# Language-model tower on one core: the high part of a split sum is copied to a PSUM bank as well, and other chunks are split

## The chip, the cores and the metric

The kernel runs on one core of a Trainium2 chip. Time is the device time of one execution in microseconds (us). The engines are PE (TensorE), DVE (VectorE), ACT (ScalarE), POOL (GpSimd) and SP, which here only issues transfers.

## The reference

`x` holds 32 x 256 token ids. Each token takes a row of `pe` (1250 x 128); then come a retention layer and a feed-forward layer with 8 experts, each on a normalised input and added to the residual `h`. All is float32.

```python
h = pe[x]
h = h + attn(layernorm(h), W, b)
h = h + ffn(layernorm(h), Wg, W1, b1, W2, b2)

def ffn(x, Wg, W1, b1, W2, b2):
    probs = softmax(x @ Wg)
    top_p = top_k(probs, 2) / sum
    out = 0
    for i in range(2):
        w_in = x * top_p[..., i:i+1]
        hid = gelu(einsum('btd,edf->ebtf', w_in, W1) + b1)     # 8 experts x 512, exact gelu
        out = out + einsum('ebtf,efd->btd', hid, W2) + sum(b2)
    return out
```

Every expert runs for both gates, so the hidden layer has 8 x 512 = 4096 rows, taken as 32 chunks of 128. As both gates meet the same weights, `x @ W1` is computed once and scaled twice, and the two Gelu results are summed before `W2`.

## The kernel before

The 8192 tokens are worked through in 16 blocks of 512. In each block five engines walk over the same 32 chunks `c`, each in its own program order, with semaphores between them. The place in such a walk is called the engine's position `c`. Blocks follow each other without a break, so PE's position 33 of a block is position 1 of the next. For each chunk:

- PE, `hidden(c)` (L837): `x @ W1` of the chunk into one of four z banks, `z[c % 4]`, as three float32r matmuls (`passes`, L760 to L762: high x high, low x high, high x low). It waits until DVE has freed the bank, that is for `scale(c - 4)`.
- DVE, `scale(c)` (L636, instruction in L650): one multiplication of 128 x 1024 reads the z bank against both rows of gates (`gate_all`, which the trace shows as `w_raw`) and writes two slots of `ring` in SBUF.
- ACT, `gelus(c)` (L461): Gelu of both slots in place.
- POOL, `add(c)` (L369): the sum of the two, 128 x 512, in SBUF; it counts up `s_ok`.
- PE, `mix(c)` (L842), at PE's position c + 8: the sum times `W2` of the chunk, accumulated in the bank `acc`. It counts up `mixed`.

`mix` of most chunks is one float32 matmul (L855, two instructions in the trace). In eight chunks of a block, the split chunks (`SPLIT_CHUNKS`, L60), it is three float32r matmuls instead. These need the sum as a high and a low part:

- ACT, `s_high(c)` (L464, instruction in L429) at ACT's position c + 2: rounds the sum into one of two buffers `s_hi`. The buffer must be free, so it waits until `mix` of the split chunk before last is done (`mixed`).
- DVE, `s_low(c)` (L631, instruction in L562) at DVE's position c + 4, behind `scale(c + 4)`: the sum less its high part into `s_lo`.

Split chunks are 0, 4, ..., 28. The high and low parts of `W2` for the eight are made once at the start, in one instruction each (`w2_hi`, `w2_lo`).

Between the chunks the engines do the front of the next block (attention, normalisation, gates) at fixed positions given by hand:

```python
POOL_AT = {"ids": 1, "gather": (2, 4, 6, 8), "rstd": 12, "exp": 20}
DVE_AT = {"att0": 5, "att1": 6, "att2": 7, "out": 10, "h_mid": 11, "stats": 12, "moments": 13,
          "x_lo": 19, "top": 21, "gate": 23}
ACT_AT = {"q": 0, "k": 1, "yT": 7, "norm": 14, "x_hi": 17, "gate_rows": 24}
PE_AT = {"q": 1, "k": 2, "scores0": 5, "scores1": 6, "yT": 10, "attended": 11, "xT": 19, "logits": 22,
         "gate_rows": 26}
```

All of this uses the last two of the eight PSUM banks, `even` and `odd`: q's transposes, one half of the scores, `y` turned back (`yT`) and `x` turned (`xT`) are in `even`; k's transposes, the other scores, the attention's output, the logits and the gates' rows are in `odd`. The subtraction for `x_lo` (L562 too) reads `even`.

Of the kernel before, what the change touches and what calls it, by code (L numbers as in the profile page):

```python
# [35 lines left out]
F32R = mybir.dt.float32r  # L36
# [9 lines left out]
TILES = BLK // P  # L46
SEQS = BLK // SEQ
EXPERTS = 8
CHUNKS = 32
# [7 lines left out]
PART_SLOTS = 8  # L57
SLOTS = SUM_SLOTS + PART_SLOTS
TAB_SLOTS = 10
SPLIT_CHUNKS = range(0, CHUNKS, 4)  # L60
SPLIT_BUFS = 2
HI_LAG, LO_LAG = 2, 4
SCORE_W = 3 * P
# [45 lines left out]
def build(nc, tok, pe, w_qkv, b_qkv, w_gate, w1, b1, w2, b2, between_d, within_d, ident_d, out, table_d, gate_d):  # L109
# [9 lines left out]
    with ctx:  # L119
# [5 lines left out]
        def sem(name):  # L125
            return ctx.enter_context(nc.semaphore(name))
# [68 lines left out]
        def sum_slot(c):  # L195

            return ring[:, PART_SLOTS + c % SUM_SLOTS, :]
# [51 lines left out]
        gate_out, gate_in = sem("gate_out"), sem("gate_in")  # L249

        z_ok, zs_ok, g_ok, s_ok = sem("z_ok"), sem("zs_ok"), sem("g_ok"), sem("s_ok")
        w2_hi_ok, w2_lo_ok, s_hi_ok, s_lo_ok = sem("w2_hi_ok"), sem("w2_lo_ok"), sem("s_hi_ok"), sem("s_lo_ok")
        mixed, yT_ok, y_psum, o_ok, stored = (sem(n) for n in ("mixed", "yT_ok", "y_psum", "o_ok", "stored"))

        def run_blocks(body_of):
# [16 lines left out]
        def tab_bank(j):  # L272

            return (z[3], acc[0], acc[1])[j % TAB_BANKS]

        block = ctx.enter_context(nc.Block())

# [147 lines left out]
        def _(act):  # L425
            b1_col = cols[:, ROW_B1:ROW_B2]

            def round_off(dst, src, done):
                act.activation(dst, src, ACT.Copy).then_inc(done, 1)  # L429
# [31 lines left out]
                act.activation(both_slots(c), both_slots(c), ACT.Gelu,  # L461
                               bias=b1_col[:, c:c + 1]).then_inc(g_ok, 1)

            def s_high(b, c):  # L464
                n = SPLIT_CHUNKS.index(c)
                if n >= SPLIT_BUFS:
                    act.wait_ge(mixed, b * CHUNKS + (SPLIT_CHUNKS[n - SPLIT_BUFS] + 1))
                elif not first(b):
                    act.wait_ge(mixed, (b - 1) * CHUNKS + (SPLIT_CHUNKS[-1] + 1))
                act.wait_ge(s_ok, b * CHUNKS + (c + 1))  # L470
                round_off(s_hi[:, n % SPLIT_BUFS, :], sum_slot(c), s_hi_ok)


            act.wait_ge(pool_consts, 5)
# [35 lines left out]
            x_high(0, 0)  # L510
            act.wait_ge(b2_twice_ok, 1)
            act.wait_ge(w2_in, 16)
            round_off(w2_hi[:], w2_sb[:, SPLIT_CHUNKS.start:SPLIT_CHUNKS.stop:SPLIT_CHUNKS.step, :], w2_hi_ok)
            for k in range(TOPK):
                copy(gate_all[:, 0, k, :], acc[k], first_gates_psum, k + 1, first_gates_ok)

            def body(b, par, rows_left=True, front_left=True):
                for c in range(CHUNKS):
                    gelus(b, c)
                    if c - HI_LAG in SPLIT_CHUNKS:  # L520
                        s_high(b, c - HI_LAG)
                    elif CHUNKS + c - HI_LAG in SPLIT_CHUNKS and not first(b):
                        s_high(b - 1, CHUNKS + c - HI_LAG)
                    if c == ACT_AT["yT"] and not first(b):
                        y_bias(b - 1, 1 - par)
                    if front_left and c == ACT_AT["norm"]:
                        normalise(b + 1, 1 - par)
                    if front_left and c == ACT_AT["x_hi"]:
                        x_high(b + 1, 1 - par)
                    if front_left and c == ACT_AT["gate_rows"]:  # L530
                        gate_rows_out(b + 1)
                    if front_left and c == ACT_AT["q"] + first(b):
                        copy(qT[:], even, q_psum, b + 2, q_ok)
                    if front_left and c == ACT_AT["k"] + first(b):
                        copy(kT[:], odd, k_psum, b + 2, k_ok)

            run_blocks((act, body))
            for c in range(CHUNKS - HI_LAG, CHUNKS):
                if c in SPLIT_CHUNKS:
                    s_high(blocks - 1, c)  # L540
            y_bias(blocks - 1, 1)

        @block.vector
        def _(dve):
# [85 lines left out]

            def s_low(b, c):  # L631
                n = SPLIT_CHUNKS.index(c)
                low(s_lo[:, n % SPLIT_BUFS, :], sum_slot(c), s_hi[:, n % SPLIT_BUFS, :], s_hi_ok,
                    b * len(SPLIT_CHUNKS) + (n + 1), s_lo_ok)

            def scale(b, par, c):  # L636
# [74 lines left out]
            w1_low(range(6, EXPERTS))  # L711
            await_logits(0)
            top_two(0)
            low(w2_lo[:], w2_sb[:, SPLIT_CHUNKS.start:SPLIT_CHUNKS.stop:SPLIT_CHUNKS.step, :], w2_hi[:], w2_hi_ok, 1, w2_lo_ok)
            gates(0)

            def body(b, par, rows_left=True, front_left=True):
                a, nxt = b + 1, 1 - par
                for c in range(CHUNKS):
                    if front_left and c == DVE_AT["moments"]:  # L720
                        await_statistics(a)
                    if front_left and c == DVE_AT["top"]:
                        await_logits(a)
                    scale(b, par, c)
                    if c - LO_LAG in SPLIT_CHUNKS:
                        s_low(b, c - LO_LAG)
                    elif CHUNKS + c - LO_LAG in SPLIT_CHUNKS and not first(b):
                        s_low(b - 1, CHUNKS + c - LO_LAG)
                    if c == DVE_AT["out"] and not first(b):
                        finish(b - 1, nxt)  # L730
                    if front_left and c == DVE_AT["att0"]:
                        att_seq(a, 0)
                    if front_left and c == DVE_AT["att1"]:
                        att_seq(a, 1)
                    if front_left and c == DVE_AT["att2"]:
                        att_norm(a)
                    if front_left and c == DVE_AT["h_mid"]:
                        residual(a, nxt)
                    if front_left and c == DVE_AT["stats"]:
                        statistics(a, nxt)  # L740
                    if front_left and c == DVE_AT["moments"]:
                        moments(moments_ok)
                    if front_left and c == DVE_AT["x_lo"]:
                        low(x_lo[:, nxt], even[:], x_hi[:, nxt], xT_ok, a + 1, x_lo_ok)
                    if front_left and c == DVE_AT["top"]:
                        top_two(a)
                    if front_left and c == DVE_AT["gate"]:
                        gates(a)

            run_blocks((dve, body))  # L750
            for c in range(CHUNKS - LO_LAG, CHUNKS):
                if c in SPLIT_CHUNKS:
                    s_low(blocks - 1, c)
            finish(blocks - 1, 1)

        @block.tensor
        def _(te):
# [84 lines left out]
            def mix(b, par, c):  # L842
                if c in SPLIT_CHUNKS:
                    n = SPLIT_CHUNKS.index(c)
                    te.wait_ge(s_lo_ok, b * len(SPLIT_CHUNKS) + (n + 1))
                else:
                    te.wait_ge(s_ok, b * CHUNKS + (c + 1))
# [67 lines left out]
            def body(b, par, rows_left=True, front_left=True):  # L915
                a, nxt = b + 1, 1 - par
                for c in range(CHUNKS):
# [2 lines left out]
                    hidden(b, par, c)  # L920
                    if c >= LAG:
                        if c == LAG and first(b):
                            te.wait_ge(w2_lo_ok, 1)
                        mix(b, par, c - LAG)
                    elif not first(b):
                        mix(b - 1, nxt, CHUNKS + c - LAG)
# [50 lines left out]
```

## Time and profile before

| | us |
|---|---|
| median of 3 runs | 932.52 |
| lowest and highest | 931.81, 932.52 |
| profiled execution | 931.66 |
| its span, first to last instruction | 929.8 |
| PE busy in the span | 897.7 (97%) |
| DVE busy | 882.5 (95%) |
| POOL busy | 794.8 (85%) |
| ACT busy | 709.6 (76%) |

The profiled execution lasted 1.86 us longer than its span. The mean granted clock of TensorE is 0.987 of full speed. Matmuls are pipelined and the ends of their records are modelled, so that PE's busy time overlaps from one matmul to the next; starts are the safer reading. A weight load (PEld) goes ahead of its matmul. Numbers in a block depend on the block's position: 16 blocks share the 929.8 us with a start of some 45 us.

### The profile page before, as it was taken

To read this page: it belongs to the slowest core of one execution; us is meant where nothing else is said; L and a number is where in the kernel's file an instruction comes from. 1 tells how busy PE (TensorE), PEld (TensorE's weight loads), DVE (VectorE), ACT (ScalarE), POOL (GpSimd) and SP (SyncE) were. 2 spreads that over 40 slices of the span, in tenths; PEclk is the share of its full clock that TensorE was granted. 3 is DMA by queue.
4 is the path that set the end of the run, shared out by engine and by line. 5 is a ranking of instruction groups with operands and counts; after the bars stand their busy time and mean duration, and the time that the engine had idled before them with its cause. 6 is when DMAs were issued, how large, how long until landed. Compare 5 with 4: busy or idle time off the path is not lost.

```text
span 929.8 us, 12936 instructions
## 1 busy us (share of the span) xinstructions
PE 897.7 (97%) x3502; PEld 606.4 (65%) x3502; DVE 882.5 (95%) x1261; ACT 709.6 (76%) x820; POOL 794.8 (85%) x703
## 2 busy tenths in 40 slices
PE   6688999999999999999999999999999999999998
PEld 5465666666666676666666666666766666666664
DVE  5789999999999999999999999999999999999995
ACT  2366868788786877878687887869788786888885
POOL 3477989989898998989899898989989898888985
PEclk9788999999999999999999999999999999999999
DMA  7720110201101010110101011010101101000000
GB/s 231 147 66 12 29 51 24 57 2 45 35 25 56 23 56 0 46 34 23 57 23 39 18 36 43 24 56 23 34 23 35 45 23 56 23 1 12 23 12 12
DMA packets 29140, 36.79 MB, mean 40 GB/s; under 512 B 10349, under 2 KB 20593, under 8 KB 29090
## 3 DMA queue, kind: packets, MB, share of 16 engines
q1 hardware_dynamic: 24162, 20.30, 7.6%
q0 software_dynamic: 4928, 15.99, 6.2%
q14 instruction: 39, 0.32, 0.1%
q8 instruction: 11, 0.18, 0.1%
HBM read 29.47 MB, written 6.82 MB: 39 GB/s over the span
## 4 chain that ended last, share of the span: by engine, by line
PE 51%; POOL 18%; DVE 16%; issue 12%; DMA 1%; DVEq 1%; POOLq 0%; ACT 0%
PE acc L855 20%; POOL ring L369 15%; DVE ring L650 8%; PE z L760 7%; PE z L762 7%; PE z L761 7%; DVE s_lo L562 2%; PE acc L762 2%; PE acc L761 2%; PE acc L760 2%; POOL rows L345 1%; PE even L767 1%; DVE stats L547 1%; DVE w_lo L562 1%; POOL rstd L353 1%
## 5 line engine op out<-in xcount | busy, mean ns | idle before, releaser
L369 POOL TENSOR_TENSOR ring<-ring 128x512 f32<-128x512 f32 x512 | 673.6, 1336 | 64.0 <-ACT ring L461 60.2
L461 ACT ACTIVATE ring<-ring,cols 128x1024 f32<-128x1024 f32 x512 | 576.3, 1146 | 175.3 <-DVE ring L650 172.7
L650 DVE TENSOR_TENSOR ring<-z,w_raw 128x1024 f32<-128x1024 f32 x512 | 601.6, 1211 | 16.7 <-PE z L762 7.9
L855 PE MATMUL acc<-ring,w_sb 128*128 128x512 f32 x768 | 393.2, 594 | 0.0
L760 PE MATMUL z<-x_hi,w_hi 128*128 128x512 f32 x512 | 314.3, 614 | 8.1 <-DVE ring L650 7.1
L762 PE MATMUL z<-x_hi,w_lo 128*128 128x512 f32 x512 | 204.0, 399 | 0.0
L761 PE MATMUL z<-x_lo,w_hi 128*128 128x512 f32 x512 | 203.4, 397 | 0.0
L562 DVE TENSOR_TENSOR s_lo<-ring,s_hi 128x512 fp32r<-128x512 f32 x128 | 168.8, 1319 | 0.6 <-ACT s_hi L429 0.5
L855 PEld LDWEIGHTS acc<-ring,w_sb 128*128 128x128 f32 x768 | 145.4, 189 | 35.7 <-issue 1.7
L760 PEld LDWEIGHTS z<-x_hi,w_hi 128*128 128x128 f32 x512 | 98.1, 192 | 86.3 <-issue 55.0
L761 PEld LDWEIGHTS z<-x_lo,w_hi 128*128 128x128 f32 x512 | 98.3, 192 | 62.9 <-issue 56.3
L762 PEld LDWEIGHTS z<-x_hi,w_lo 128*128 128x128 f32 x512 | 97.2, 190 | 22.9
L429 ACT ACTIVATE s_hi<-ring 128x512 fp32r<-128x512 f32 x128 | 78.8, 616 | 2.1 <-PE acc L762 2.0
L345 POOL DMA_INDIRECT rows<-row_q_k_v_by_id,ids_now x60 | 62.4, 1040 | 10.0 <-issue 7.5
L760 PE MATMUL acc<-s_hi,w_hi 128*128 128x512 f32 x128 | 51.1, 399 | 1.9 <-DVE s_lo L562 1.9
L762 PE MATMUL acc<-s_hi,w_lo 128*128 128x512 f32 x128 | 51.1, 399 | 0.0
L761 PE MATMUL acc<-s_lo,w_hi 128*128 128x512 f32 x128 | 50.9, 398 | 0.0
L438 ACT ACTIVATE xn<-h_mid,minus_shift,rstd 128x128 f32<-128x128 f32 x64 | 26.2, 480 | 5.5 <-POOL minus_shift L359 5.5
L760 PEld LDWEIGHTS acc<-s_hi,w_hi 128*128 128x128 f32 x128 | 24.0, 188 | 8.4 <-DVE s_lo L562 2.3
L761 PEld LDWEIGHTS acc<-s_lo,w_hi 128*128 128x128 f32 x128 | 24.1, 188 | 6.2 <-issue 0.5
L762 PEld LDWEIGHTS acc<-s_hi,w_lo 128*128 128x128 f32 x128 | 24.0, 187 | 5.4
L351 POOL TENSOR_TENSOR var_eps<-mean_var,eps 128x4 f32<-128x4 f32 x17 | 3.4, 202 | 25.5 <-DVE mean_var L558 25.5
(112 smaller groups left out, 556.1 us busy)
## 6 DMA issues: line engine op xcount, KB each, us to landing
w_raw<-gate_by_token SPq DMA_DIRECT2D x15, 512.0 KB, 3.7
out_h<-w_raw SPq DMA_DIRECT2D x16, 256.0 KB, 2.6
row_q_k_v_by_id<-ring SPq DMA_DIRECT2D x5, 448.0 KB
w_raw<-in_L_ffn_W SPq DMA_DIRECT2D x1, 2048.0 KB, 8.4
rows<-row_q_k_v_by_id,ids_now POOLq DMA_INDIRECT x60, 3.4
ring<-in_L_tok_pe SPq DMA_DIRECT2D x2, 280.0 KB
row_q_k_v_by_id<-ring SPq DMA_DIRECT2D x5, 52.0 KB
gate_by_token<-gate_rows SPq DMA_DIRECT2D x15, 4.0 KB
```

The costliest lines, as they stand in the source:

```text
L345: pool.indirect_dma_start(out=dst, out_offset=None, in_=table, in_offset=bass.IndirectOffsetOnAxis(ap=ids_now[:, t:t + 1], axis=0)).then_i ...
L353: pool.tensor_tensor(rstd[:], var_eps[:], minus_half[:, 0:TILES], ALU.pow).then_inc(rstd_ok, 1)
L369: pool.tensor_tensor(sum_slot(c), sum_slot(c), part_slot(c), ALU.add).then_inc(s_ok, 1)
L429: act.activation(dst, src, ACT.Copy).then_inc(done, 1)
L438: act.activation(xn[:, t, :], h_mid[:, par, t, :], ACT.Identity, bias=minus_shift[:, t:t + 1], scale=rstd[:, t:t + 1]).then_inc(normed, 1)
L461: act.activation(both_slots(c), both_slots(c), ACT.Gelu, bias=b1_col[:, c:c + 1]).then_inc(g_ok, 1)
L562: dve.tensor_tensor(dst, full, hi.bitcast(F32), ALU.subtract).then_inc(done, 1)
L650: dve.tensor_tensor(both_slots(c), both, gate_all[:, par], ALU.mult).then_inc(zs_ok, 1)
L760: te.matmul(psum, w_hi, m_hi, start=start, stop=False)
L761: te.matmul(psum, w_hi, m_lo, start=False, stop=False)
L762: return te.matmul(psum, w_lo, m_hi, start=False, stop=stop)
L855: mm = te.matmul(acc[par][:], w2_sb[:, c, :], sum_slot(c), **ends)
```

## The change

Split chunks become 10, 12, 18, 20, 22, 23, 24 and 25, eight as before. `s_high` now makes two copies on ACT: one into `s_hi` as before (for PE), and one of the same sum into the bank `even` or `odd` (`SPLIT_BANK`). `s_low` reads the second copy out of the bank instead of `s_hi`. Ahead of the copy to a bank ACT waits until the subtraction that read the bank last is done (`s_lo_ok`), and for four of the chunks until the last reader in the front is done with it (`BANK_FROM`). PE's `mix` of a split chunk waits for `s_hi` as well as for `s_lo`. As no split chunk lies in the last positions, the branches that ran `s_high` and `s_low` of a block in the next one fall away. `w2_hi` and `w2_lo` are made in three runs of chunks (10, 12; 18, 20, 22; 23, 24, 25).

```diff
-SPLIT_CHUNKS = range(0, CHUNKS, 4)
+SPLIT_BANK = {10: 0, 12: 1, 18: 0, 20: 0, 22: 0, 23: 1, 24: 0, 25: 1}
+SPLIT_CHUNKS = list(SPLIT_BANK)
+BANK_FROM = {10: "out", 12: "h_mid", 18: "x_lo", 23: "gate_rows"}
...
-            def s_high(b, c):
+            def await_bank(b, n, front_left):
+
+                banks = [SPLIT_BANK[k] for k in SPLIT_CHUNKS]
+                before = [k for k in range(n) if banks[k] == banks[n]]
+                if before:
+                    act.wait_ge(s_lo_ok, b * len(SPLIT_CHUNKS) + (before[-1] + 1))
+                if SPLIT_CHUNKS[n] in BANK_FROM:
+                    what = BANK_FROM[SPLIT_CHUNKS[n]]
+                    if what == "out" and first(b):
+                        act.wait_ge(att_ok, 2 * TILES)
+                    elif what == "out":
+                        act.wait_ge(o_ok, b)
+                    elif what == "h_mid" and front_left:
+                        act.wait_ge(h_mid_ok, b + 2)
+                    elif what == "x_lo" and front_left:
+                        act.wait_ge(x_lo_ok, b + 2)
+                    elif what == "gate_rows" and front_left:
+                        act.wait_ge(gate_rows_ok, b + 1)
+
+            def s_high(b, c, front_left):
                 n = SPLIT_CHUNKS.index(c)
                 if n >= SPLIT_BUFS:
                     act.wait_ge(mixed, b * CHUNKS + (SPLIT_CHUNKS[n - SPLIT_BUFS] + 1))
...
                 act.wait_ge(s_ok, b * CHUNKS + (c + 1))
                 round_off(s_hi[:, n % SPLIT_BUFS, :], sum_slot(c), s_hi_ok)
+                await_bank(b, n, front_left)
+                round_off((even, odd)[SPLIT_BANK[c]][:].bitcast(F32R), sum_slot(c), s_hi_copied)
...
-            round_off(w2_hi[:], w2_sb[:, SPLIT_CHUNKS.start:SPLIT_CHUNKS.stop:SPLIT_CHUNKS.step, :], w2_hi_ok)
+            for part, chunks in W2_RUNS:
+                round_off(w2_hi[:, part, :], w2_sb[:, chunks, :], w2_hi_ok)
...
                     if c - HI_LAG in SPLIT_CHUNKS:
-                        s_high(b, c - HI_LAG)
-                    elif CHUNKS + c - HI_LAG in SPLIT_CHUNKS and not first(b):
-                        s_high(b - 1, CHUNKS + c - HI_LAG)
+                        s_high(b, c - HI_LAG, front_left)
...
             def s_low(b, c):
                 n = SPLIT_CHUNKS.index(c)
-                low(s_lo[:, n % SPLIT_BUFS, :], sum_slot(c), s_hi[:, n % SPLIT_BUFS, :], s_hi_ok,
+                low(s_lo[:, n % SPLIT_BUFS, :], sum_slot(c), (even, odd)[SPLIT_BANK[c]][:], s_hi_copied,
                     b * len(SPLIT_CHUNKS) + (n + 1), s_lo_ok)
...
             def mix(b, par, c):
                 if c in SPLIT_CHUNKS:
                     n = SPLIT_CHUNKS.index(c)
+                    te.wait_ge(s_hi_ok, b * len(SPLIT_CHUNKS) + (n + 1))
                     te.wait_ge(s_lo_ok, b * len(SPLIT_CHUNKS) + (n + 1))
```

## Rows read from the trace of the kernel before

**Rows 1.** Busy time by engine in one block; columns: stretch, length, PE, PEld, DVE, ACT, POOL, granted clock, DMA share, GB/s.
```profile
401.06:455.73 54.67, 54.14 (x214) 36.43 (x214) 53.75 (x76) 43.59 (x51) 49.22 (x44) 1.00 0.12 34
```

**Rows 2.** Groups by line and shape; columns: form and count, busy us, mean ns, idle before.
```profile
L650 DVE TENSOR_TENSOR ring<-z,w_raw 128x1024 f32<-128x1024 f32 x512 | 601.6, 1211 | 16.7 <-PE z L762 7.9 <-ACT w_raw L433 4.2 <-DVE stats L547 2.2
...
L562 DVE TENSOR_TENSOR s_lo<-ring,s_hi 128x512 fp32r<-128x512 f32 x128 | 168.8, 1319 | 0.6 <-ACT s_hi L429 0.5
...
L562 DVE TENSOR_TENSOR x_lo<-even,x_hi 128x512 fp32r<-128x512 f32 x16 | 11.1, 691 | 3.6 <-ACT xT L444 3.6
...
L620 DVE TENSOR_TENSOR gate<-top_exp,odd 128x8 f32<-128x8 f32 x16 | 2.6, 162 | 0.5
```

**Rows 3.** Timeline of weight loads: first and last wait of this kind.
```profile
242.99 0.19 PEld L760 LDWEIGHTS z<-x_hi,w_hi 128*128 128x128 f32 x1 [0.83 <-DVE ring L650]
...
790.77 0.19 PEld L760 LDWEIGHTS z<-x_hi,w_hi 128*128 128x128 f32 x1 [0.87 <-DVE ring L650]
```

**Rows 4.** Timeline of PE: the transposes of `y_turn` at position 10 of three blocks.
```profile
123.76 0.60 PE L767 MATMUL even<-ident,w_raw 128*128 128x128 f32 x4
...
231.65 0.60 PE L767 MATMUL even<-ident,w_raw 128*128 128x128 f32 x4
...
341.23 0.60 PE L767 MATMUL even<-ident,w_raw 128*128 128x128 f32 x4
```

**Rows 5.** Timeline of PE at positions 15 to 17 of one block.
```profile
403.35 0.79 PE L760 MATMUL z<-x_hi,w_hi 128*128 128x512 f32 x1
...
404.90 0.79 PE L760 MATMUL z<-x_hi,w_hi 128*128 128x512 f32 x1
...
406.00 0.39 PE L760 MATMUL acc<-s_hi,w_hi 128*128 128x512 f32 x1
...
406.47 0.40 PE L762 MATMUL acc<-s_hi,w_lo 128*128 128x512 f32 x1
407.39 0.50 PE L760 MATMUL z<-x_hi,w_hi 128*128 128x512 f32 x1 [0.53 <-DVE ring L650]
```

**Rows 6.** Timeline of DVE: four multiplications in a row.
```profile
425.66 4.60 DVE L650 TENSOR_TENSOR ring<-z,w_raw 128x1024 f32<-128x1024 f32 x4
```

**Rows 7.** Timeline of ACT in one block.
```profile
409.82 0.61 ACT L429 ACTIVATE s_hi<-ring 128x512 fp32r<-128x512 f32 x1
410.34 1.64 ACT L438 ACTIVATE xn<-h_mid,minus_shift,rstd 128x128 f32<-128x128 f32 x4
411.88 3.22 ACT L461 ACTIVATE ring<-ring,cols 128x1024 f32<-128x1024 f32 x3
415.00 0.57 ACT L429 ACTIVATE x_hi<-even 128x512 fp32r<-128x512 f32 x1
...
449.11 0.67 ACT L450 ACTIVATE w_raw<-acc,b_twice 128x512 f32<-128x512 f32 x1
```

**Rows 8.** Block 0: timelines of DVE, POOL and PE, and one window.
```profile
71.87 3.59 DVE L562 TENSOR_TENSOR s_lo<-ring,s_hi 128x512 fp32r<-128x512 f32 x1
...
69.92 4.99 POOL L369 TENSOR_TENSOR ring<-ring 128x512 f32<-128x512 f32 x4
...
75.52 0.50 PE L760 MATMUL acc<-s_hi,w_hi 128*128 128x512 f32 x1 [1.88 <-DVE s_lo L562]
...
77.56 0.80 PE L760 MATMUL z<-x_hi,w_hi 128*128 128x512 f32 x1 [1.08 <-DVE ring L650]
78.16 0.63 PE L761 MATMUL z<-x_lo,w_hi 128*128 128x512 f32 x1
...
83.94 0.40 PE L761 MATMUL z<-x_lo,w_hi 128*128 128x512 f32 x1
...
77.00:80.00 3.00, 2.44 (x6) 1.64 (x6) 3.00 (x8) 2.21 (x3) 1.97 (x5) 0.50 0.00 0
```

**Rows 9.** Who waited for whom; columns: us in total, times, longest.
```profile
ACT s_hi L429 <- PE acc L762: 2.0, 2, 1.3
...
DVE odd L611 <- POOL top_exp L365: 1.2, 1, 1.2
```

More of the change, by code:

```diff
@@ L251, in build @@
         z_ok, zs_ok, g_ok, s_ok = sem("z_ok"), sem("zs_ok"), sem("g_ok"), sem("s_ok")
-        w2_hi_ok, w2_lo_ok, s_hi_ok, s_lo_ok = sem("w2_hi_ok"), sem("w2_lo_ok"), sem("s_hi_ok"), sem("s_lo_ok")
+        w2_hi_ok, w2_lo_ok, s_hi_ok, s_hi_copied, s_lo_ok = sem("w2_hi_ok"), sem("w2_lo_ok"), sem("s_hi_ok"), sem("s_hi_copied"), sem("s_lo_ok")
         mixed, yT_ok, y_psum, o_ok, stored = (sem(n) for n in ("mixed", "yT_ok", "y_psum", "o_ok", "stored"))
@@ L274, in tab_bank, with split_runs @@
             return (z[3], acc[0], acc[1])[j % TAB_BANKS]
+        def split_runs():
+            n = 0
+            while n < len(SPLIT_CHUNKS):
+                step = SPLIT_CHUNKS[n + 1] - SPLIT_CHUNKS[n] if n + 1 < len(SPLIT_CHUNKS) else 1
+                m = n + 1
+                while m < len(SPLIT_CHUNKS) and SPLIT_CHUNKS[m] - SPLIT_CHUNKS[m - 1] == step:
+                    m += 1
+                yield slice(n, m), slice(SPLIT_CHUNKS[n], SPLIT_CHUNKS[m - 1] + 1, step)
+                n = m
+        W2_RUNS = list(split_runs())
         block = ctx.enter_context(nc.Block())
@@ L537, in _ @@
             run_blocks((act, body))
-            for c in range(CHUNKS - HI_LAG, CHUNKS):
-                if c in SPLIT_CHUNKS:
-                    s_high(blocks - 1, c)
             y_bias(blocks - 1, 1)
@@ L713, in _ @@
             top_two(0)
-            low(w2_lo[:], w2_sb[:, SPLIT_CHUNKS.start:SPLIT_CHUNKS.stop:SPLIT_CHUNKS.step, :], w2_hi[:], w2_hi_ok, 1, w2_lo_ok)
+            for n, (part, chunks) in enumerate(W2_RUNS):
+                low(w2_lo[:, part, :], w2_sb[:, chunks, :], w2_hi[:, part, :], w2_hi_ok, n + 1, w2_lo_ok)
             gates(0)
@@ L726, in body @@
                         s_low(b, c - LO_LAG)
-                    elif CHUNKS + c - LO_LAG in SPLIT_CHUNKS and not first(b):
-                        s_low(b - 1, CHUNKS + c - LO_LAG)
                     if c == DVE_AT["out"] and not first(b):
@@ L750, in _ @@
             run_blocks((dve, body))
-            for c in range(CHUNKS - LO_LAG, CHUNKS):
-                if c in SPLIT_CHUNKS:
-                    s_low(blocks - 1, c)
             finish(blocks - 1, 1)
@@ L922, in body @@
                         if c == LAG and first(b):
-                            te.wait_ge(w2_lo_ok, 1)
+                            te.wait_ge(w2_lo_ok, len(W2_RUNS))
                         mix(b, par, c - LAG)
```

## The prediction

> **What bounds the kernel now.** I read the busy time of one block first [rows 1]. In 54.67 us PE is busy 54.14 and DVE 53.75: two engines are full, POOL (49.22) and ACT (43.59) are not. A busy share can't say which of the two sets the pace, so I looked for who waits. DVE's 512 multiplications sat idle for 16.7 us in the whole run, start and end included [rows 2], while PE waits for DVE once a block: at position 17 `hidden` needs the z bank that `scale(13)` frees. There are eleven such waits, one a block from 242.99 us to 790.77 us, of 0.83 to 1.39 us, 10.86 in all [rows 3]. Of each, about 0.17 costs nothing: in the block of [rows 5] the matmul could have started one step of 0.235 (406.00 to 406.47 is two) after 406.47 and started at 407.39, 0.69 late, and it is 0.50 long where an unwaited one is 0.39, so 0.80 is lost of an idle time that the weight load shows as 0.97. Eleven waits less 0.17 each is 9.0 us.
>
> The transposes of `y_turn` confirm it. From 123.76 to 231.65 us two blocks take 107.89, 53.95 each, while the four z banks still let PE run ahead of DVE; the next two take 109.58, 54.79 each [rows 4]. So PE's own floor is about 53.95, DVE sets about 54.7, and all that a faster DVE can win in a steady block is 0.8 us.
>
> Block 0 holds more. There `s_low(8)` takes 3.59 us while POOL runs four additions of 4.99 us [rows 8]; it ends 0.55 after they do. Behind it `mix(8)` starts at 75.52, after an idle 1.88, and the next `hidden` at 77.56, after 1.08. After these two waits the granted clock is 0.50, the 1.2 GHz level, in 77 to 80 us. From the second matmul of one position to that of the second after it (78.16 to 83.94) it takes 5.78 us, where two positions at full clock take 2 x 1.55 (403.35 to 404.90 [rows 5]) = 3.10.
>
> **The change part by part.** *The subtraction.* `s_low` with both operands in SBUF takes 1.319 us on average [rows 2]. No row has the PSUM tile as second operand. Bounds: 0.691, the subtraction `x_lo` of the same shape with a PSUM operand, and 1.319 if that relieves nothing. I take 0.691: it is the nearest in form, and the 512 multiplications that read a z bank stand at their mean of 1.211 whatever POOL does [rows 2]. That takes 8 x 0.628 = 5.0 us from DVE's 53.75 a block. The Trainium skill ("SBUF — State Buffer", section "Who interferes with whom") says that a DVE instruction with two SBUF inputs contends for one shared read interface with a GpSimd instruction that reads SBUF, one holding it until it is done, and that an instruction with at most one SBUF input does not; the 3.59 us subtraction under POOL's run agrees, and by this rule the value is 0.69 as well.
>
> *The move of the chunks.* No subtraction is left at positions 0, 4, 8 and 12, where the attention, residual and moment work is. DVE reaches `scale(13)` at least four subtractions of about 1.3 us earlier, more than the 0.97 by which PE waits. So the wait of [rows 3] goes: -9.0 us. In block 0 chunks 0, 4 and 8 are whole, `mix(8)` waits for POOL's sum alone, and the two waits and the half clock go: each wait is the idle time and the 0.16 by which a matmul of 0.395 overlaps the next step of 0.235, so (1.88 + 0.16) + (1.08 + 0.16) + (5.78 - 3.10) = 2.04 + 1.24 + 2.68 = 6.0 us. Together -15.0 us, and no more than this.
>
> *The extra copy on ACT.* From SBUF into a PSUM bank there is no row. Bounds: 0.57 (`x_hi`, out of a bank) and 0.67 (`yT`, out of a bank, with a bias) [rows 7]. The `s_hi` copy of the same source is 0.61 and is followed 0.52 later. I take 0.595, between the rows that share the bank and the source, and 0.52 from start to start. Eight of them add 4.2 us to ACT's 43.6 of 54, which other work hides everywhere but in one place.
>
> *That place: a ring through three engines.* `s_hi` keeps two buffers, so `s_high(24)`, at ACT's position 26, waits for `mixed` of chunk 22, which PE reaches at position 30; `s_high(25)` at 27 waits for chunk 23, at PE's 31. With chunks four apart the same wait was for PE's position c at ACT's c + 2; with 22, 23, 24, 25 it is for PE's c + 6 at ACT's c + 2. Behind the waiting `s_high(24)` stand ACT's next Gelu and the second copy; DVE's `s_low(24)` stands in front of `scale(29)`, and PE's `hidden` of the next block's chunk 1 needs `scale(29)`. Set 0 where `hidden(31)` starts, right behind `mix(22)`, and allow 0.04 for a hand-over (my choice). The last matmul of `mix(22)` started at -0.235 and ends at 0.165; `s_hi` starts at 0.205, the copy at 0.725 and ends at 1.32; the subtraction starts at 1.36; the multiplication follows 0.61 later (0.69 less the overlap of 0.08: four multiplications take 4.60, 1.13 from start to start, and one is 1.21 [rows 2, 6]), at 1.97, and ends at 3.18; PE may start at 3.22. Until then PE has two `hidden` and two split `mix`, 12 x 0.235 = 2.82. Late 0.40, and 0.11 for the longer first matmul: 0.51. Second turn: after the copy ACT has Gelu(27) at 1.245 (three take 3.22, so 1.04 apart [rows 7]), `s_hi(25)` at 2.28, its copy from 2.80 to 3.395, the subtraction from 3.435 to 4.125, and `mix(25)` may start at 4.165. PE is there at 3.22 + 0.11 + 0.705 = 4.035: 0.13 + 0.11 = 0.24 more. So 0.75 us a block. (`scale(30)` then ends at 5.255, before PE has done `mix(25)` and the transposes of q.)
>
> With the bounds of the copy: at 0.57 about 0.65. At 0.67, and with nothing of one ACT or DVE instruction overlapping the next, PE starts at 3.465, `mix(25)` at 4.68 where PE is there at 4.28: 1.27. Fourteen block ends have this. The last full block's successor has no `q_turn`, so `scale(30)` (4.045 to 5.255) is waited for too: 1.2. In the drain `mix(25)` starts at 4.165 where its place was 2.115: with the restart 2.2, and some 0.4 for POOL's last sums. The sum: 14 x 0.75 + 1.2 + 2.6 = 14.3 us come back.
>
> The Trainium skill ("ScalarE: Activation LUTs", section "Step-by-step: what each stage is for") says that an ACTIVATE reaches PSUM with lower latency than SBUF, which no run here shows. If it gives what reading a bank gives, the estimate is 0.57 a copy and the sum 14 x 0.65 + 1.1 + 2.4 = 12.6, so 929.3 us.
>
> *The rest.* DVE between the logits and position 28 has seven multiplications (7.9), four subtractions (2.4) and small operations (each near 0.16 [rows 2], about 1.2 together), 11.5 us, while PE does nine positions, five whole and four split, 5 x 1.55 + 4 x 1.41 = 13.4: no wait but in the ring. Weights in three runs instead of one: some 0.3 us on ACT and DVE at the start, hidden because DVE then waits 1.2 for POOL's `top_exp` anyway [rows 9]; without that cover, 0.3 in all. PE's second wait in `mix` is met before the first, nothing. PE's matmuls stay the same in number. POOL's additions lose their contention, off the path.
>
> Sum: 931.66 (the profiled execution) - 15.0 + 14.3 = 931.0; the median of the runs, 932.52, is 0.9 above it. A change under 0.2% (1.9 us) is about what a measurement of this kernel can't tell from none.
>
> **The rivals.** *All of it is won.* If ACT's wait for `mixed` isn't met late, the 15.0 us stay: 917. For it: now ACT waits for `mix` only twice in the whole run, 2.0 us [rows 9], and DVE gains five times what PE lacks. Against it: PE's position 30 lies behind ACT's 26 by the code, and DVE's lead can't shorten a ring that begins at PE.
>
> *Slower: the ring costs more than the old wait.* One mechanism at one place, the block end. At the upper bounds, 1.27 a block: 14 x 1.27 + 1.7 + 2.7 = 22.2 against 15.0: 939. It decides from (15.0 - 1.2 - 2.6) / 14 = 0.80 us a block, 0.05 above my value. For it: extra waits with registers stand in front of each copy, and I gave them nothing. Against it: ACT's instructions do overlap [rows 7].
>
> *The subtraction isn't relieved* (stays at 1.32). Then it lengthens both turns of the ring, to about 1.7 a block, while the gain from the moved chunks stays: 14 x 1.7 + 2 + 4 - 15.0 = +14.8, 946. Against it: all that reads a bank [rows 2].
>
> **How the numbers follow.** Ring near my price, 927 to 934: 0.55 (faster 0.21, same 0.29, slower 0.05). All won, 917 to 923: 0.15. Ring dearer, 934 to 942: 0.24 (same 0.02, slower 0.22). Not relieved: 0.06. So faster 0.36, same 0.31, slower 0.33, and 931. The range, 921 to 939, leaves out most of the first rival, the end of the second and the third.
>
> **What would show it.** Right: `s_lo` at 0.69 in each of 128; no PE wait at position 17; no half clock at 77 us; a wait of ACT's `s_hi` for PE of about 0.3 us or more at position 26, a wait of PE for `scale(29)` near 0.4 at each block end; y_turn to y_turn about 54.7. Wrong: 53.95 between them (all won), or PE waits at block ends over 0.8 (slower), or a wait somewhere that I don't name, such as `scores0` for ACT's copies of q and k behind the bunch.

## The result and the profile after

| | us |
|---|---|
| before, median of 4 runs | 932.52 (931.81 to 933.05) |
| changed, median of 4 runs | 939.34 (938.55 to 940.57) |
| ratio, with its 95% interval | 1.0075 (1.0057 to 1.0092) |
| profiled execution of the changed kernel, its span | 939.39, 937.6 |

The change makes the kernel 0.75% slower, where the forecast was 931.0. First the busy time of the whole span, from the page of the changed kernel:

```profile
PE 902.9 (96%) x3502; PEld 601.0 (64%) x3502; DVE 806.5 (86%) x1263; ACT 768.5 (82%) x950; POOL 766.1 (82%) x703
```

DVE got 76 us of relief (882.5 before) and ACT 59 us of new work; PE works as much as before and ends later. The groups by line and shape (form and count; busy us, mean ns; idle before) show that each single operation does what the change says:

```profile
L682 DVE TENSOR_TENSOR ring<-z,w_raw 128x1024 f32<-128x1024 f32 x512 | 607.1, 1215 | 64.2 <-PE odd L846 24.2 <-POOL ring L384 17.8 <-PE z L790 8.5
L444 ACT ACTIVATE s_hi<-ring 128x512 fp32r<-128x512 f32 x128 | 79.3, 619 | 19.0 <-POOL ring L384 9.9 <-PE acc L790 9.2
L594 DVE TENSOR_TENSOR s_lo<-ring,even 128x512 fp32r<-128x512 f32 x80 | 54.3, 679 | 13.4 <-ACT even L444 13.4
L444 ACT ACTIVATE even<-ring 128x512 fp32r<-128x512 f32 x80 | 46.7, 584 | 0.0
L594 DVE TENSOR_TENSOR s_lo<-ring,odd 128x512 fp32r<-128x512 f32 x48 | 32.7, 680 | 5.2 <-ACT odd L444 5.2
L444 ACT ACTIVATE odd<-ring 128x512 fp32r<-128x512 f32 x48 | 27.7, 577 | 0.0
```

The subtraction fell from 1.319 us [rows 2] to 0.68, the copy costs 0.58. But DVE's 512 multiplications, idle for 16.7 us in front of them before [rows 2], now wait 64.2 us. In one block by windows (length, PE, PEld, DVE, ACT, POOL), the answer to [rows 1], DVE is no longer full and PE is:

```profile
171.38:226.22 54.84, 54.66 (x215) 36.46 (x213) 49.00 (x76) 47.26 (x59) 47.33 (x43) 1.00 0.12 34
```

PE is "busy" for 54.66 us with work that took 53.95 [rows 4]; with its overlapping, modelled ends the busy share hides a wait. The starts of `y_turn`'s transposes on PE don't hide it:

```profile
171.38 0.60 PE L795 MATMUL even<-ident,w_raw 128*128 128x128 f32 x4
...
226.22 0.60 PE L795 MATMUL even<-ident,w_raw 128*128 128x128 f32 x4
...
282.98 0.60 PE L795 MATMUL even<-ident,w_raw 128*128 128x128 f32 x4
...
337.79 0.60 PE L795 MATMUL even<-ident,w_raw 128*128 128x128 f32 x4
```

54.84, 56.76, 54.81 us: one block in two is dearer. All 13 full blocks between block 1's transposes and block 14's take 54.81 to 54.84, except five, with 56.44 to 56.76. The five hold the ends of blocks 3, 5, 7, 9 and 11, where the engines' loops over pairs of blocks jump back. So there are two losses. The first is the ring at the end of every block. On ACT:

```profile
260.00 0.63 ACT L444 ACTIVATE s_hi<-ring 128x512 fp32r<-128x512 f32 x1 [0.37 <-PE acc L790]
260.54 0.59 ACT L444 ACTIVATE even<-ring 128x512 fp32r<-128x512 f32 x1
```

and on DVE at the same block end:

```profile
261.15 0.69 DVE L594 TENSOR_TENSOR s_lo<-ring,even 128x512 fp32r<-128x512 f32 x1 [0.72 <-ACT even L444]
261.76 1.22 DVE L682 TENSOR_TENSOR ring<-z,w_raw 128x1024 f32<-128x1024 f32 x1
263.23 0.69 DVE L594 TENSOR_TENSOR s_lo<-ring,odd 128x512 fp32r<-128x512 f32 x1 [0.25 <-ACT odd L444]
263.83 2.35 DVE L682 TENSOR_TENSOR ring<-z,w_raw 128x1024 f32<-128x1024 f32 x2
269.23 5.75 DVE L682 TENSOR_TENSOR ring<-z,w_raw 128x1024 f32<-128x1024 f32 x5 [3.04 <-PE acc L884]
```

ACT's `s_hi` of chunk 24 waits for PE, DVE's subtraction for ACT's copy, and PE for the multiplication behind it, as its weight loads show (the first row is this wait, the second belongs to the second loss):

```profile
263.03 0.19 PEld L788 LDWEIGHTS z<-x_hi,w_hi 128*128 128x128 f32 x1 [0.54 <-DVE ring L682]
...
270.51 0.19 PEld L788 LDWEIGHTS z<-x_hi,w_hi 128*128 128x128 f32 x1 [2.34 <-DVE ring L682]
```

The second loss is the last row of DVE: ahead of the first multiplication of block 4 DVE stands still for 3.04 us, and PE waits 2.34 for the bank. The row names PE, and in three of the five instances the named releaser is POOL, but neither is what DVE waits for: by the code (L676, L680) this multiplication needs the `mix` of chunk 16, which stands at PE's position 24, and POOL's sum of chunk 24, which ACT read at 260.00 already. The gates' transfer had landed at 261.4. This happens at five block ends (3.04, 2.74, 2.79, 3.05, 2.74 us), always the jump of the loop. The kernel before has the same jump, and there DVE lost next to nothing:

```profile
271.26 1.04 DVE L562 TENSOR_TENSOR s_lo<-ring,s_hi 128x512 fp32r<-128x512 f32 x1
272.44 4.62 DVE L650 TENSOR_TENSOR ring<-z,w_raw 128x1024 f32<-128x1024 f32 x4
```

(1.04 ends at 272.30; 0.14 idle. At the third jump it is 0.32, at the other three DVE has no idle time.) Around the changed kernel's gap the queue q14, which carries instructions, moves three packets of 8 KB, in 264 to 270 us; the kernel before moves three at its jump as well, in 267 to 273.

### The profile page after: what moved, and what is told of

It is laid out like the page before. It is cut to its first block, busy times and chain, and to the rows that moved or that the text cites. A ratio compares the mean times of both kernels' runs of the same rounds, so it can differ in the third digit from the quotient of the medians.

```text
span 937.6 us, 13304 instructions
## 1 busy us (share of the span) xinstructions
PE 902.9 (96%) x3502; PEld 601.0 (64%) x3502; DVE 806.5 (86%) x1263; ACT 768.5 (82%) x950; POOL 766.1 (82%) x703
## 4 chain that ended last, share of the span: by engine, by line
PE 82%; POOL 6%; issue 4%; DVE 4%; ACT 2%; DMA 1%; POOLq 0%; DVEq 0%; ACTq 0%
PE acc L884 33%; PE z L788 12%; PE z L789 11%; PE z L790 11%; POOL ring L384 4%; PE acc L788 2%; DVE ring L682 2%; PE even L795 2%; PE acc L790 2%; PE acc L789 2%; PE odd L846 1%; PE even L816 1%; ACT even L444 1%; DVE w_lo L594 1%; PE odd L832 1%
## 5 line engine op out<-in xcount | busy, mean ns | idle before, releaser
L384 POOL TENSOR_TENSOR ring<-ring 128x512 f32<-128x512 f32 x512 | 648.4, 1292 | 113.5 <-ACT ring L476 109.5
L682 DVE TENSOR_TENSOR ring<-z,w_raw 128x1024 f32<-128x1024 f32 x512 | 607.1, 1215 | 64.2 <-PE odd L846 24.2
L476 ACT ACTIVATE ring<-ring,cols 128x1024 f32<-128x1024 f32 x512 | 567.5, 1143 | 109.8 <-DVE ring L682 109.6
L788 PE MATMUL z<-x_hi,w_hi 128*128 128x512 f32 x512 | 326.1, 637 | 8.6 <-DVE ring L682 6.7
L360 POOL DMA_INDIRECT rows<-row_q_k_v_by_id,ids_now x60 | 59.4, 990 | 10.1 <-issue 9.7
L594 DVE TENSOR_TENSOR s_lo<-ring,even 128x512 fp32r<-128x512 f32 x80 | 54.3, 679 | 13.4 <-ACT even L444 13.4
L444 ACT ACTIVATE even<-ring 128x512 fp32r<-128x512 f32 x80 | 46.7, 584 | 0.0
L594 DVE TENSOR_TENSOR s_lo<-ring,odd 128x512 fp32r<-128x512 f32 x48 | 32.7, 680 | 5.2 <-ACT odd L444 5.2
L594 DVE TENSOR_TENSOR x_lo<-even,x_hi 128x512 fp32r<-128x512 f32 x16 | 11.1, 692 | 20.3 <-ACT xT L459 20.3
```

Source lines behind the costliest of these rows:

```text
L360: pool.indirect_dma_start(out=dst, out_offset=None, in_=table, in_offset=bass.IndirectOffsetOnAxis(ap=ids_now[:, t:t + 1], axis=0)).then_i ...
L384: pool.tensor_tensor(sum_slot(c), sum_slot(c), part_slot(c), ALU.add).then_inc(s_ok, 1)
L476: act.activation(both_slots(c), both_slots(c), ACT.Gelu, bias=b1_col[:, c:c + 1]).then_inc(g_ok, 1)
L594: dve.tensor_tensor(dst, full, hi.bitcast(F32), ALU.subtract).then_inc(done, 1)
L682: dve.tensor_tensor(both_slots(c), both, gate_all[:, par], ALU.mult).then_inc(zs_ok, 1)
L788: te.matmul(psum, w_hi, m_hi, start=start, stop=False)
```

## The experiments

Every ratio is to the kernel before, timed with it on the same chip; each median is of 5 to 12 runs. The runs were made on several chips: a difference of two medians and the same difference by the ratios lie within about 1 us of each other.

| | what | us | ratio, 95% interval |
|---|---|---|---|
| e1 | DVE written out | 932.09 | 1.0004 (0.9993 to 1.0016) |
| e2 | DVE's loop over four blocks | 934.15 | 1.0037 (1.0024 to 1.0050) |
| e3 | kernel before, DVE written out | 927.51 | 0.9950 (0.9919 to 0.9982) |
| e4 | four buffers | 930.19 | 0.9989 (0.9975 to 1.0004) |
| e5 | e1 and e4 | 916.61 | 0.9845 (0.9824 to 0.9865) |
| e6 | e1, subtraction reads SBUF | 934.73 | 1.0032 (1.0019 to 1.0045) |
| e7 | e1, no copy | 925.07 | 0.9932 (0.9913 to 0.9951) |
| e8 | e5, chunks spread | 914.59 | 0.9821 (0.9800 to 0.9841) |
| e9 | e8, no copy | 914.81 | 0.9815 (0.9793 to 0.9837) |
| e10 | e8, two buffers | 914.78 | 0.9814 (0.9792 to 0.9836) |
| e11 | e8, loop kept | 917.36 | 0.9840 (0.9817 to 0.9864) |
| e12 | e11, jump at position 23 | 916.29 | 0.9822 (0.9802 to 0.9842) |
| e13 | chunks spread, nothing else | 917.51 | 0.9834 (0.9810 to 0.9857) |
| e14 | e13, no copy | 916.55 | 0.9825 (0.9806 to 0.9844) |
| e15 | jump at position 23, nothing else | 931.90 | 1.0002 (0.9987 to 1.0016) |

**The jump (e1, e2, e3).**

```diff
...
-            run_blocks((dve, body))
+            run_all((dve, body))      # e1, e3: 16 bodies, no loop
+            run_fours((dve, body))    # e2: Fori over four blocks
```

> The changed kernel, with DVE's program written out for all 16 blocks instead of a loop over pairs of blocks; DVE's instructions and waits stay the same and in the same order, and the other four engines keep their loops. Theory 1 (the jump): DVE's 2.74 to 3.05 us of idle time ahead of the first multiplication of blocks 4, 6, 8, 10 and 12 is the time in which its code is fetched after the loop's jump. Then the five gaps go, PE's five waits behind them (1.5 to 2.3 us each, some 9.3 in all) go with them, and the time falls from 939.3 to about 930. Theory 2 (data: the gates' transfer, or a z bank that is late at a pair's first block): the instructions wait for the same things, the gaps stay, and the time stays at 939. Theory 3 (the ring of ACT, DVE and PE at the block end is simply dearer than I priced it, 1.27 a block): every block end stays as it is, 939.

> The changed kernel, with DVE's loop taken over four blocks at a time instead of two: two jumps back instead of five, all else the same. Theory 1 (the jump): three of the five gaps of about 3 us go, the two at the jumps stay, and the time falls by three fifths of 9.3, 5.6 us, to about 934. Theory 2 (data at every pair) and theory 3 (the ring alone): no change, 939.

> The kernel before, with DVE's program written out for all 16 blocks: the control. There the same jumps leave DVE idle 0.14 to 0.32 us each, because queued multiplications cover the fetch. Theory 1: at most 5 x 0.3 = 1.5 us are won, 931 to 932.5. If writing out DVE's program were worth something by itself, whatever the change, it would fall by as much as the changed kernel does, some 9 us to 923.

In e1 DVE's work and its order are the same, and the gap is gone; the timeline of DVE at the same block end has one unbroken run of eight multiplications:

```profile
263.95 9.14 DVE L689 TENSOR_TENSOR ring<-z,w_raw 128x1024 f32<-128x1024 f32 x8
```

All of e1's full blocks take 54.82 to 54.86 us. In e2 just the two blocks with a jump left are dear (56.60 and 56.38). The queue of instructions moved in the changed kernel and in e1, as the DMA views have it (packets, MB, share):

```profile
q14 instruction: 39, 0.32, 0.1%
```

```profile
q14 instruction: 22, 0.18, 0.1%
```

Seventeen packets fewer, and e2 with two jumps lies between, with 32: as only DVE's program differs, they were DVE's code, fetched again for the loop. The kernel before moves the same 39, so the fetch is not new; what is new is that DVE stands still for it. Data and semaphores, theory 2, are out. The time of e1 is 1.1 us above my forecast of the whole change. In its profiled execution 1.3 us more were lost in the drain, where the granted clock was 0.50, the 1.2 GHz level, from 918.4 to 921.8 us, after waits of PE of 0.63 and 1.14 us; the changed kernel's profiled drain has the same two waits (0.63 and 1.13) and full clock until 935.3, so what made the clock fall in e1 is not shown. So the five blocks with a jump, 8.8 us dearer together in the trace of the changed kernel than their neighbours, can show as 7.2 us between the medians. The Trainium skill ("Runtime: NRT & Kernel Launch", section "Instruction fetch mechanics") says that a taken branch to a target outside the part of the program that is held near the engine forces a fetch by DMA before execution goes on; these rows agree, with about 3 us on DVE.

The control e3 gained more than the 1.5 us I allowed: 0.5%, some 4.7 us, with a wide interval. From the fourth interval between the transposes on, ten blocks take 54.51 to 54.65 us where the kernel before has 54.62 to 55.18, 0.2 us less on average, so about 2 in all. Its runs spread from 921.83 to 931.74, and the fastest have a mean granted clock of 0.995 against 0.988 in the profiled one, which had a spell of half clock in block 0 like that of [rows 8]. That the lack of this spell makes the rest is likely but not shown, as the fast ones were not traced.

**The ring (e4, e5).**

```diff
-SPLIT_BUFS = 2
+SPLIT_BUFS = 4
```

> The changed kernel with four buffers each for the high and low parts in SBUF instead of two, all loops kept. ACT's high part of chunk 24 then waits for the mix of chunk 18 and not of 22, so the ring from PE over ACT and DVE back to PE at the block end is gone. The ring was read as 0.88 us a block, some 12.3 in all with what the four banks let PE run ahead. If DVE's sequencer is no longer held by the subtractions of chunks 24 and 25, it comes to the jump earlier too, and PE's four z banks cover the fetch: then 939.3 - 12.3 - 9.3 = about 918. If the gap at the jump costs PE its 9.3 us whatever stands in front of it: about 927. If ring and gap are not what costs (data at every pair, a slower copy): 935 or more.

> Four buffers for the high and low parts and DVE's program written out, both at once; all else as in the changed kernel. With four buffers and the loop kept the blocks inside a pair took 54.33 us and those with a jump 55.9 to 56.3. If the jump and the ring are separate costs, all blocks take 54.33 and the 9 us of the five jumps go: about 921. If the two hide each other in part, 924 to 928.

Neither number came as expected. In e4 blocks without a jump fell only to 54.33 us, and those with one still took 55.92 to 56.27; DVE's gap is the same though nothing of the two-buffer ring stands in front of it:

```profile
266.65 3.49 DVE L682 TENSOR_TENSOR ring<-z,w_raw 128x1024 f32<-128x1024 f32 x3 [3.02 <-PE acc L884]
```

So it wasn't the subtractions' wait for the two-buffer ring that made the jump visible, as I had thought; and PE's four banks don't cover it here either. In e5 all blocks take 54.04 to 54.08. The loop on DVE thus costs more without the ring: 13.6 us with four buffers (930.2 less 916.6), 7.2 with two (939.3 less 932.1). Some 10 of the 13.6 lie in the five blocks with a jump; the others take 54.33 in e4 already from the loop's first turn, ahead of any jump. What makes these 0.27 us a block stays open; with the chunks spread (e11 below) they are not there.

**The operand's place and the copy (e6, e7).** Both with DVE written out and two buffers.

```diff
-                low(s_lo[:, n % SPLIT_BUFS, :], sum_slot(c), (even, odd)[SPLIT_BANK[c]][:], s_hi_copied,
+                low(s_lo[:, n % SPLIT_BUFS, :], sum_slot(c), s_hi[:, n % SPLIT_BUFS, :], s_hi_copied,   # e6
+                low(s_lo[:, n % SPLIT_BUFS, :], sum_slot(c), s_hi[:, n % SPLIT_BUFS, :], s_hi_ok,       # e7
-                await_bank(b, n, front_left)                                                            # e7
-                round_off((even, odd)[SPLIT_BANK[c]][:].bitcast(F32R), sum_slot(c), s_hi_copied)        # e7
```

> The changed kernel with DVE's program written out (932.1), and with the subtraction reading the high part from SBUF again; ACT's copy to the bank is still made and nothing reads it, so only the operand's place differs. Theory 1 (the operand's place is what shortens the subtraction): it goes back from 0.68 to about 1.3 us in most instances, each turn of the ring at the block end grows by about 0.6, and the time rises by 0.6 to 1.2 us a block, to 941 to 951. Theory 2 (the chunks' new places shorten it, since POOL is then busy elsewhere): the subtraction stays near 0.7 and the time at 932.

> The move of the split chunks alone, with DVE's program written out: no copy to a bank, the subtraction reads the high part from SBUF. The ring loses ACT's second copy (0.52 us a turn) and gains the longer subtraction (0.63), so by the ring alone the time is 0.1 to 0.2 us a block above that with the copy, 933 to 936. If DVE, again busy for nearly 54 us of a block, cannot catch up what it loses in the ring, it is 940 or more. If the copy on ACT is what costs most, it falls below 930.

The subtraction from SBUF, by groups, in e6 and in e7:

```profile
L601 DVE TENSOR_TENSOR s_lo<-ring,s_hi 128x512 fp32r<-128x512 f32 x128 | 108.6, 848 | 19.5 <-ACT even L451 14.4 <-ACT odd L451 5.1
```

```profile
L599 DVE TENSOR_TENSOR s_lo<-ring,s_hi 128x512 fp32r<-128x512 f32 x128 | 117.9, 921 | 1.8 <-ACT s_hi L451 1.8
```

0.85 and 0.92 us, not 1.32: at their new places the subtractions run beside POOL's additions for less time, 0.44 us each in e6 and 0.63 in e7 on average, where it was 1.04 before. The 20 subtractions of e6 that no addition overlaps take 0.69 us with both operands in SBUF, hardly more than out of a bank, where 0.68 holds with an addition beside (94 of the 128 in the changed kernel) and without. Of the 0.64 us that the subtraction became shorter, 0.40 to 0.47 come from the move of the chunks and 0.17 to 0.24 from the bank. e6 is 2.6 us above e1, between my two theories. And e7, the move without the copy, is 7.0 us faster than e1 (1.3 of them can be the slower clock in e1's drain: eight of its twelve runs have the mean clock of the profiled one, 0.990 to 0.991). Its blocks take 54.51 us against 54.83: where the chunks are bunched, the copy costs the ring more than the shorter subtraction gives back. The change's own idea is thus a loss where it was put.

**Other chunks (e8, e10, e9).** All three with DVE written out; e8 and e9 with four buffers, e9 without the copy as in e7.

```diff
-SPLIT_BANK = {10: 0, 12: 1, 18: 0, 20: 0, 22: 0, 23: 1, 24: 0, 25: 1}
+SPLIT_BANK = {10: 0, 12: 1, 14: 1, 18: 0, 20: 0, 22: 0, 24: 0, 26: 1}
-BANK_FROM = {10: "out", 12: "h_mid", 18: "x_lo", 23: "gate_rows"}
+BANK_FROM = {10: "out", 12: "h_mid", 18: "x_lo", 26: "gate_rows"}      # not in e9, where nothing reads it
...
```

> A better version, if the readings so far hold: four buffers, DVE's program written out, and the eight split chunks taken as 10, 12, 14, 18, 20, 22, 24 and 26 instead of 10, 12, 18, 20, 22, 23, 24 and 25, with 14 and 26 in the bank odd. All is computed as before. With four buffers the remaining 0.38 us of a block above PE's floor of 53.95 was read as ACT's pace in the four neighbouring chunks: a Gelu and two copies are 2.08 us there, against 1.41 of one position of PE. If so, the spread chunks give 53.95 a block, and 15 x 0.38 = 5.7 us fewer than with the bunch: about 915 to 917. If the 0.38 comes from elsewhere (the copies' load on ACT in the whole block), the time stays at the 921 of the version with the bunch.

> The spread chunks with the copy to a bank and DVE's program written out, but two buffers instead of four. ACT's high part of chunk c at its position c + 2 then waits for PE's mix two split chunks earlier, which for chunks two apart is PE's position c + 4. If that wait for a PE that is behind in position is what the ring is made of, part of it stays: above 916, up to the 932.1 that the bunched chunks with two buffers took; by the two positions of PE that ACT is ahead (about 3 us) against the four that it was ahead in the bunch, half of the 15.5 us between 932.1 and 916.6: about 922 to 924. If only the bunch made the ring, it is 915.

> The spread chunks (10, 12, 14, 18, 20, 22, 24, 26) with four buffers and DVE's program written out, but without the copy to a bank: the subtraction reads the high part from SBUF, where it took 0.92 us in the version with the move alone against 0.68 out of a bank. All is computed. Theory 1 (the copy matters only through DVE's load, and DVE has slack once PE sets the pace): eight subtractions cost DVE 1.9 us a block more, it stays under 53.96, and the time is that with the copy, 914 to 916. Theory 2 (the shorter subtraction is needed for PE to keep its floor): 54.5 a block as with the move alone, 922 or more.

e8's transposes on PE, one block apart:

```profile
169.76 0.60 PE L802 MATMUL even<-ident,w_raw 128*128 128x128 f32 x4
...
223.72 0.60 PE L802 MATMUL even<-ident,w_raw 128*128 128x128 f32 x4
```

53.96 us, in all 13 blocks: PE's floor of [rows 4] throughout. On ACT there are now two Gelus between one pair of copies and the next:

```profile
201.61 0.62 ACT L451 ACTIVATE s_hi<-ring 128x512 fp32r<-128x512 f32 x1
202.13 0.57 ACT L451 ACTIVATE even<-ring 128x512 fp32r<-128x512 f32 x1
202.65 2.17 ACT L483 ACTIVATE ring<-ring,cols 128x1024 f32<-128x1024 f32 x2
204.73 0.61 ACT L451 ACTIVATE s_hi<-ring 128x512 fp32r<-128x512 f32 x1
```

From one `s_hi` to the next ACT takes 3.12 us, while PE does one whole and one split position (1.55 and 1.41, 2.96 together): nearly even, and a little lead covers the rest. In the bunch it was 2.08 (260.00 to 262.10 in the changed kernel is 2.10) against 1.41, three times in a row. e10 with two buffers is the same 914.8, and ACT's `s_hi` waits for PE only 1.8 us in the whole run, against 9.2 in the changed kernel. My half-way estimate of 922 to 924 was wrong: the wait for a PE that is two positions behind is met in time. So the ring took both, the bunch and the two buffers: without the bunch (e10) a block stands at the floor, and with the bunch but four buffers (e5) it is 0.10 us above. e9 shows that, once PE sets the pace, the copy is worth nothing: the subtraction takes 1.00 us from SBUF and the time is the same.

**The jump again (e11, e12, e15).** e11 is e8 with `run_blocks` for DVE. e12 and e15 move the place at which DVE's loop is cut:

```diff
...
-            run_blocks((dve, body))
+            ahead, behind = range(23), range(23, CHUNKS)
+            body(0, 0)
+            body(1, 1)
+            body(2, 0, part=ahead)
+            with dve.Fori(1, blocks // 2 - 1) as j:
+                body(j * 2, 0, part=behind)
+                body(j * 2 + 1, 1)
+                body(j * 2 + 2, 0, part=ahead)
...
```

> The spread chunks with the copy and four buffers, and DVE's loop over pairs of blocks kept, its jump between position 31 and position 0. With the bunch and four buffers the loop cost 13.6 us against the program written out (930.2 against 916.6): five gaps of about 3 us on DVE, of which PE lost 1.9 to 2.0 each, and the blocks after each gap were a little slower. If a jump costs the same here, the time is 914.6 + 10 to 13.6, so 925 to 928. If PE, at its floor, has more lead, less: 920.

> As the spread chunks with four buffers and DVE's loop kept, but with the loop's jump moved within the block, from in front of position 0 to in front of position 23, behind DVE's wait for the logits (about 1.7 us a block), after which multiplications stand ready. If the gap is the time to fetch code, less the work that stands queued in front of the jump, then queued multiplications cover some of it here as they did in the kernel before, and the time is 915 to 920. If a jump costs its 3 us of DVE wherever it stands, it is as with the jump at the block's end: 925 to 928.

> The changed kernel with its bunched chunks, two buffers and the copy, with DVE's loop kept and its jump moved from in front of position 0 to in front of position 23, behind the wait for the logits. If the jump's cost is code that is fetched while DVE has nothing queued, it is hidden here, all blocks take the 54.83 that they took with the program written out, and the time is 930 to 933. If a loop on DVE costs its 7 us wherever the jump stands as long as the ring is there: 937 to 940.

e11 loses only 2.8 us to the jumps (1.8 by the ratios; the five blocks take 54.27 to 54.54 us, 2.1 more together, and the others 53.95 or 53.96), less than I expected. That no ring has eaten PE's lead just ahead of the jump is the likely reason. With the jump in front of position 23 most of it is covered: e12's blocks all take 53.95 to 53.97, and e15, still with bunch, ring and five jumps, is at 931.9 where the program written out has 932.1 (its blocks take 54.81 to 54.93, and three 55.11 to 55.18). DVE in e12, from its wait for the logits past the jump:

```profile
300.27 1.22 DVE L689 TENSOR_TENSOR ring<-z,w_raw 128x1024 f32<-128x1024 f32 x1 [1.80 <-POOL ring L391]
301.41 0.38 DVE L644 MAX8 top<-odd 128x8 f32<-128x8 f32 x4
301.71 1.21 DVE L689 TENSOR_TENSOR ring<-z,w_raw 128x1024 f32<-128x1024 f32 x1
302.83 0.68 DVE L601 TENSOR_TENSOR s_lo<-ring,even 128x512 fp32r<-128x512 f32 x1
304.00 1.23 DVE L689 TENSOR_TENSOR ring<-z,w_raw 128x1024 f32<-128x1024 f32 x1 [0.49 <-PE z L806]
```

The first row names POOL, but by the code it is the logits that DVE waits for there, and PE's last matmul for them ends at 300.04. The last row is the first behind the jump: 0.49 us idle here, 0.43 to 0.68 at the five jumps, where it was 2.74 to 3.05. The work from 300.27 to 303.51 stood ready when the wait for the logits ended, and the fetch went on beside it: two packets of q14 start at 301.9 and 304.3. As e12 and e15 keep the loop and the waits that it makes, it is not the loop as such that cost the time. What the jump costs hangs on the work that DVE has in hand when it comes.

**The choice of chunks alone (e13, e14).** e13 is the changed kernel with the two lines of e8; e14 leaves the copy out as well.

> The changed kernel with one edit: the chunks 10, 12, 14, 18, 20, 22, 24, 26 in place of 10, 12, 18, 20, 22, 23, 24, 25; two buffers, DVE's loop and the copy to a bank as they are. If the bunch of neighbours made both the ring and the reason that the jump costs PE 1.9 us, the time is as with four buffers and the loop, 916 to 919. If the two buffers and the loop do harm together though neither does alone, 922 or more.

> As the one before, two buffers and DVE's loop kept, but without the copy to a bank: the subtraction reads the high part from SBUF. All is computed. With DVE's program written out the copy made no difference (914.8 against 914.6). If DVE's backlog covers the jump as it did in the kernel before, the slower subtractions cost nothing here either and may hide the jump better: 915 to 918. If DVE with 1.9 to 2.5 us more work a block catches up too late behind a jump: 920 or more.

Two lines turn the loss of 0.75% into a gain of 1.7%. The gap at the jump is still there on DVE:

```profile
264.43 1.23 DVE L689 TENSOR_TENSOR ring<-z,w_raw 128x1024 f32<-128x1024 f32 x1 [1.70 <-PE z L797]
266.67 5.75 DVE L689 TENSOR_TENSOR ring<-z,w_raw 128x1024 f32<-128x1024 f32 x5 [1.02 <-PE acc L891]
```

1.70 and 1.02 us, nearly the 3.04 of the changed kernel; but that block takes 54.34 us, 0.38 above PE's floor, where the changed kernel's was 1.9 above its neighbours. e14 can't be told from e13 by its time, but its longer subtractions leave DVE with more in hand: ahead of the first multiplication behind the jump it is idle for 0.49 to 0.70 us, where e13 has 1.65 to 1.70; the second gap stays at 0.98 to 1.27. The fastest are e8, e9 and e10, 914.6 to 914.8, which beat the kernel before by 1.8%.

## Why the prediction was wrong

*The bound and the floor* held: 53.95 us was read from two blocks, and e8 runs all of them at 53.96.

*What goes* held. The subtraction is 0.680 (0.691 taken), the waits at position 17 are gone, the granted clock is full in block 0 after 56 us. Block 1's transposes come at 116.55 and not at 123.76, so 7.2 us earlier, where I had 6.0.

*What comes back by the ring* held in its place and order and was a little too small. From `hidden(31)` to the next block's `hidden(1)` on PE I had 3.22 us, and it is 3.23:

```profile
259.80 0.39 PE L788 MATMUL z<-x_hi,w_hi 128*128 128x512 f32 x1
...
263.03 0.51 PE L788 MATMUL z<-x_hi,w_hi 128*128 128x512 f32 x1
```

A block was put at 0.75 above the floor and is 0.88 (54.83 less 53.95). That is past the 0.80 from which I had said the ring alone decides, and e1 bears it out: no gain that can be measured. The drain was put at 2.6 and is 2.5: from the last full block's transposes to the end of the span 44.0 us before (929.8 less 885.8) and 46.5 after (937.6 less 891.1).

*The step that failed* is "The rest", with its "no wait but in the ring". DVE's load there was summed by durations, and code was taken to cost nothing. It costs about 3 us of DVE at each of five jumps, and 7.2 us of the kernel's time (939.34 less 932.09; by the ratios to the kernel before 0.71%, 6.6 us). Before, DVE had multiplications in hand and lost nothing at three of the jumps and 0.14 and 0.32 us at two. (What was expected of e3 calls it 0.14 to 0.32 at each, which is too much.) The change took this backlog away; e12 and e15, which put the jump where there is one, bear this out. My sum asked of each new cost what hides it, but not what the removed backlog itself had been hiding. The sum without this term gave 931.0, and the kernel without the jumps takes 932.1. That these are so near is in part luck: the start won 1.2 us more than I had, and the ring cost some 14 x 0.13 = 1.8 more.

*The rivals.* "The ring costs more" named 939, the time that came, by a mechanism that did not happen: 1.27 a block were needed for it and 0.88 came. That the number agrees bears nothing out. "Not relieved" is out with the 0.68. "All of it is won" is what e8 shows to be possible: 914.6, below its 917.

*The prices of the copy and of the subtraction.* The copy to a bank took 0.577 and 0.584 us against 0.619 into SBUF in the same trace, so 0.57 would have been the nearer term; this agrees with the Trainium skill ("ScalarE: Activation LUTs", section "Step-by-step: what each stage is for"), by which an ACTIVATE reaches PSUM sooner. With both operands in SBUF the subtraction took 0.85 to 1.00 us in e6, e7 and e9, and 0.68 out of a bank; this agrees with the contention with GpSimd in the Trainium skill ("SBUF — State Buffer", section "Who interferes with whom"), and so does the 0.69 of e6 where no addition ran beside. But most of the old 1.319 was the old place of the subtraction, which my sum had put down to the operand.

## What to carry to other kernels

When a change removes the backlog of the engine that set the pace, list what that backlog was hiding, the code fetch at a loop's jump first, and put the jump behind a wait after which work stands ready. Helper work of several engines should be spread at the pace of the engine that sets the time: eight split chunks two or more apart cost nothing where four in a row, with two buffers, made a ring. Before an engine is relieved by new work on another, try the move of its work alone: here the move, well spread, is worth 1.8% with the copy and without.

## What the runs showed of the hardware

A jump back in DVE's loop of two blocks stopped DVE for 2.7 to 3.1 us when nothing was queued, for at most 0.32 us in the kernel before, and for 0.41 to 0.68 in e12 and e15, where work was. The same subtraction took on average 0.68 us out of a bank, and 0.85, 0.92, 1.00 or 1.32 with both operands in SBUF, by when it ran; the 20 of e6 that no addition of POOL overlapped took 0.69. A copy by ACT from SBUF into a PSUM bank took 0.577 to 0.584 us, and into SBUF 0.619.
